# Reordering the end of the first layer's attention: last projection, butterfly rest and bias row

### What is the reference?

```python
x = _layernorm(x + _L0_attn_ref(x, ...), axis=-1)
x = _layernorm(x + _L0_ffn_ref(x, ...), axis=-1)

def _L0_ffn_ref(x, W_exp, b_exp, up_weights, up_bias, down_weights, W_con, b_con, down_bias):
    ...
    h = jnp.einsum('bsd,dh->bsh', x, W_exp) + b_exp
    h = butterfly(h, up_weights, D_HIDDEN)
    h = jax.nn.gelu(h + up_bias, approximate=False)
    h = butterfly(h, down_weights, D_HIDDEN)
    y = jnp.einsum('bsh,hd->bsd', h, W_con) + b_con
    return y + down_bias
```

### What was edited?

The bias row's parts 4 to 11 go from steps 0 to 3 to step 16, its last six from step 16 to step 18, both ahead of the jobs of their step. The join through DRAM goes behind the loads of the down weights. GpSimd leaves out its butterfly parts in steps 14 to 16 and runs the last six after its last scaling. The last projection `Y` stands ahead of the norm's transposes of groups 0 to 2 on TensorE.

```diff
-    row_parts = {-1: range(0, 4), U: range(2 * mats.ROW_STAGES, mats.PARTS)}
-    for m in range(4):
-        row_parts[m] = range(4 + 2 * m, 6 + 2 * m)
+    FIRST = 4
+    row_parts = {-1: range(0, FIRST), U: range(FIRST, 2 * mats.ROW_STAGES),
+                 STEPS: range(2 * mats.ROW_STAGES, mats.PARTS)}
...
             mats.load_bias(sp, k.dram)
+            mats.load_down(sp, k.dram)
             mats.join_row(sp)
-            mats.load_down(sp, k.dram)
...
-                upto = 8 + max(0, m) * (len(parts) - 8) // U
+                upto = 8 + m * (len(parts) - 8) // U if m < U - 2 else len(parts) if m > U else 0
                 for pass_, n in parts[done:upto]:
                     mats.ready(pool, pass_, n)
                     mats.part(g, own, pass_, n)
...
                     mm.then_inc(o_full, 1)
-                    if u == U - 1:
-                        for g in range(NG - 1):
-                            norm.tensor(pe, g)
                 for kind, tg in later[m]:
                     job(kind, tg)
...
                         mm.then_inc(t_full, 1)
+            for g in range(NG - 1):
+                norm.tensor(pe, g)
...
+                bias_row(m)
                 for kind, tg in jobs_at[m]:
                     if not of_act((kind, tg)):
                         take(kind, tg)
                         if kind == "Y":
                             dve.wait_ge(dve_took, done_by[kind, tg])
                             norm.vector_stats(own, tg)
-                bias_row(m)
                 if m == U:
-                    row.wait()
                     for g in range(NG - 1):
                         norm.vector_scale(dve, own, g)
+            row.wait()
             dve.wait_ge(norm.xn_ready, NG - 1)
```

### Where does the old version spend its time?

How to read it: one execution, slowest core, us unless ns; L and a number is a source line. 1 busy time by engine, 2 the same in 40 slices (tenths; PEclk the granted TensorE clock), 3 DMA queues, 4 the chain that set the end, 5 groups by cost and what they waited for, 6 DMA issues and landing times. The chain is left out here.

```text
span 2723.6 us, 52858 instructions
## 1 busy us (share of the span) xinstructions
PE 2487.5 (91%) x20724; PEld 1492.6 (55%) x20724; DVE 1810.0 (66%) x3337; ACT 1537.7 (56%) x2923; POOL 1258.7 (46%) x1640
## 2 busy tenths in 40 slices
PE   6867999999999999898898779998969999989998
PEld 4754577777777777576476423333532222227776
DVE  8984676776677667686587566664558888853333
ACT  5544566666666665576475545564125776764443
POOL 6761666666666666453243246663343333320000
PEclk8987999999999999999999889998988999999999
DMA  3101100010010000211011031000023000000000
GB/s 121 67 2 62 27 21 24 23 25 24 20 25 24 24 21 13 73 33 29 20 34 29 23 113 36 32 32 4 1 60 125 27 24 25 24 1 1 5 5 9
DMA packets 55914, 87.29 MB, mean 32 GB/s; under 512 B 18186, under 2 KB 26378, under 8 KB 54515
## 3 DMA queue, kind: packets, MB, share of 16 engines
q1 hardware_dynamic: 55668, 83.91, 10.6%
HBM read 46.32 MB, written 7.34 MB: 20 GB/s over the span
## 5 line engine op out<-in xcount | busy, mean ns | idle before, releaser
L1295 POOL TENSOR_TENSOR l_probs<-l_probs,l_row_inv 128x1024 f32<-128x1024 f32 x256 | 481.5, 1901 | 290.2 <-DVE l_row_inv L1406 290.2
L2594 ACT ACTIVATE l_probs_T<-bank 128x512 f32<-128x512 f32 (+3 forms) x896 | 439.4, 555 | 267.3 <-PE bank L2449 264.4
L2519 DVE TENSOR_REDUCE l_lowest<-bank 128x1 f32<-128x1024 f32 (+7 forms) x512 | 486.9, 984 | 154.8 <-PE bank L2431 83.0
L1418 DVE CUSTOM_DVE_ANT_0 l_probs<-bank,l_neg_bias 128x1024 f32<-128x1024 f32 x256 | 303.3, 1222 | 201.5 <-PE bank L1325 199.9
L1489 ACT COPY l_probsT<-bank 128x512 f32<-128x512 f32 x256 | 149.9, 586 | 297.9 <-PE bank L1342 297.9
L1479 ACT ACTIVATE l_probs<-l_probs,l_neg_max 128x1024 f32<-128x1024 f32 x256 | 292.6, 1146 | 13.1 <-DVE l_neg_max L1418 9.6
L2428 PE MATMUL bank<-l_k_rows,l_q_rows 72*128 72x512 bf16 (+2 forms) x896 | 270.8, 375 | 28.0 <-DMA l_q_rows<-l_parts_q 22.1
L2449 PE MATMUL bank<-l_q_rows,l_k_rows 120*128 120x512 bf16 (+3 forms) x896 | 261.4, 361 | 21.3 <-POOL l_q_rows L2354 18.4
L1342 PEld LDWEIGHTS bank<-ident,l_probs 128*128 128x128 f32 x2048 | 220.3, 141 | 102.3 <-POOL l_probs L1295 88.6
L1325 PE MATMUL bank<-l_k,l_q 64*128 64x512 f32 x1024 | 259.6, 626 | 11.4 <-DVEq L48 7.1
L2466 PE MATMUL bank<-l_probs_T,l_v_pair 128*32 128x512 f32 (+3 forms) x1792 | 251.3, 561 | 11.3 <-issue 4.3
(11 more groups left out here) (365 smaller groups left out, 4083.2 us busy)
## 6 DMA issues: line engine op xcount, KB each, us to landing
l_rot_across<-l_rot SPq DMA_DIRECT2D x256, 64.0 KB, 2.0
l_k_rows<-l_parts_k SPq DMA_DIRECT2D x64, 144.0 KB
l_q_rows<-l_parts_q SPq DMA_DIRECT2D x192, 48.0 KB
f1l_v_skewed<-f1l_v SPq DMA_DIRECT2D x64, 130.0 KB, 2.3
f_coef<-in_L_up_weights SPq DMA_DIRECT2D x3, 1536.0 KB, 12.5
f_coef<-in_L_down_weights SPq DMA_DIRECT2D x9, 512.0 KB, 5.7
f_w<-in_L_w SPq DMA_DIRECT2D x2, 2304.0 KB, 15.5
f1w_tab<-in_F_xpos SPq DMA_DIRECT2D x2, 1024.0 KB, 6.7
```

Of the source, the lines that this page charges most:

```text
L1295: nc.gpsimd.tensor_tensor(p, p, rinv[:, u:u + 1].broadcast_to([P, L]), ALU.mult).then_inc(p_full.sem, 1)
L1418: nc.vector.tensor_tensor_reduce(probs[:, n % RING, j, :], slots[j][:, :], nbias[:, odd, j, c0:c0 + L], 1.0, HUGE, ALU.add, ALU.min, nmax[ ...
L2519: v_.tensor_reduce(low[:, j, 0, qt:qt + 1], s_slot[place["scores", p, n] % 2][:, 0:seen(qt)], AX.X, ALU.min).then_inc(s_free, 1)
L2594: nc.scalar.activation(pT[:, slot_of(t - 1, n), c0:c1], ring[bank][:, c0 - half * 512:512], ACT.Exp, scale=-1.0).then_inc(e_full, 1)
```

### What were the times without the change?

| what | us |
|---|---|
| median of 3 runs | 2726.45 (2725.44 to 2728.88) |
| the profiled execution: its time | 2725.4 |
| its span in the profile | 2723.6 |
| VectorE busy in 100 to 140 us | 35.90 of 40 |
| TensorE busy in 100 to 140 us | 34.12 of 40 |
| GpSimd busy in 100 to 140 us | 30.44 of 40 |
| TensorE busy in 180 to 195 us, granted clock 0.61 | 8.26 of 15 |
| TensorE busy in 205 to 220 us, granted clock 0.89 | 15.00 of 15 |

### Faster or slower?

The edit hardly moved the run time (-0.19%).

The changed kernel takes 2721.11 us, median of 11 runs (2716.45 to 2727.14), against 2726.45 us of before, median of 11 (2724.33 to 2731.7): ratio 0.9981, 95% interval 0.9972 to 0.9990, or 5.3 us less (2.7 to 7.6 by the interval). The forecast was 2723.5 us with a range of 2718.5 to 2728.5; within 0.2% was named as the likeliest, and the ratio lies at the edge of that.

The account below looks back on a forecast made before the run. VectorE, busy almost without a gap, was taken to set the step through the first layer's attention. Steps -3.7, end of stage +0.3 and TensorE's clock +0.5 gave -2.9 us: 2723.5 us, range 2718.5 to 2728.5.

Parts of the forecast that it names:

- the end of the stage: First layer's attention after 176.9 us: last projection's addition starts near 202.4 against 202.13 before, +0.3 us.
- the clock: TensorE ahead of the feed-forward block: idle longer, so 0.5 us is added for its clock.
- The main cause: Steps 0 to 3, VectorE: the row's 12 small operations, each waiting for GpSimd, leave and take 11.0 us out.
- the cap on what comes back of the 11.0 us: Steps 0 to 3: TensorE's chain to the scores limits the gain to at most 4.4 us; 3.7 us counted.
- 3.2 us earlier: TensorE's chain from value copy through projections and transposes to the scores VectorE needs at 72.3: this much earlier, step by step.
- narrow operations 14.5: End of the stage: the 12 row operations beside GpSimd's last scaling and six deferred parts, about 14.5 us from 176.9.
- scalings 3.8: End of the stage: three norm scalings follow the 12 row operations, 3.8 us, hiding the row's trip through DRAM.
- wide stages 6.1: Ahead of the last projection's addition: three wide stages without GpSimd, about 0.68 us an operation, 6.1 us.
- 202.4: End of the stage: start of the last projection's addition, in us, against 202.13 before.
- the row's trip through DRAM: End of the stage: estimated 4.5 us, hidden by the three norm scalings.
- beside the path: End of the stage: TensorE's earlier projection and GpSimd's earlier scaling lie off the path that sets the last addition.
- The side on which it would have been slower: Wide row stages keep 5.2 us each: +9.5 us more, about 2733 us; slower given 0.09.

### Why was the prediction right in direction and too small?

The kernel became 5.3 us faster (0.9981, interval 0.9972 to 0.9990); the forecast said 2.9 us, and its range held the time. Between the trace of before and that of the change, the steps gave 5.1 us where 3.7 were forecast, the end of the stage gave 0.8 where a loss of 0.3 was forecast, and the clock took 1.2 where 0.5 were forecast. Besides, 1.8 us came from the start and 1.4 went missing in later stages, where both kernels have the same code. That the total came out inside the range is in part luck.

**The main cause, as forecast: the bias row's small operations left steps 0 to 3.** There VectorE had almost no gap, and twelve operations of 0.17 to 0.21 us each held it for 11.0 us, as they waited for GpSimd. They now stand behind the last softmax weights ("narrow" below: 8 partitions of 64 numbers), and the row's last nine operations ("wide": one partition of 512) behind the norm scalings. In the trace of the change steps 0 to 5 take 52.4 us instead of 57.5, and from step 6 to the last inverse weights the two kernels are alike (96.2 and 96.1 us). Four traces with these operations in the steps, whatever else was changed, took 57.5 to 60.0 us there, three without them 50.8 to 53.8; where two traces begin alike, within 0.25 us, the move gives 6.2 to 6.7 us. A pair of row products took 0.35 us with GpSimd idle and up to 3.46 us with GpSimd's scaling under way. The Trainium skill, in SBUF — State Buffer, section Who interferes with whom, states that a VectorE instruction with two inputs in SBUF contends with a GpSimd instruction that reads SBUF, for a port pair that is an exclusive lock. The 0.35 and 3.46 us agree with that.

**The step that failed: the cap on what comes back of the 11.0 us, "at most 4.4, I count 3.7".** The forecast let the scores of step 5 start 3.2 us earlier, added the 1.2 us that they had lain ready for VectorE, and took off 0.7 without a reason. The idea was right: once VectorE is freed, TensorE's chain from the value copy through query projection, ScalarE, key projection and transposes to the next scores sets the pace, and VectorE waited 1.96, 2.32 and 0.44 us for scores where it had not waited before. The size was off. I let the chain keep its length. From the end of VectorE's value copy to the end of the scores it took 11.25 us before and 10.22 after; its query projection took 1.13 us instead of 2.08, at a granted clock of 1.00 instead of 0.50, so at 2.4 GHz instead of 1.2, after an idle time of 1.19 us instead of 2.53. All four traces with the narrow operations in the steps have a chain of 10.6 to 12.0 us, the three without 9.2 to 10.2. Measured from step 0, the scores start 4.5 us earlier, not 3.2, and step 6 starts 5.1 us earlier, not 3.7; with the starts alike it is the 6.2 to 6.7 us above, beyond the cap of 4.4 either way. Why an earlier start makes the steps longer was not taken apart.

**The end of the stage: forecast +0.3 us, measured -0.8.** The forecast did not add up: narrow operations 14.5, scalings 3.8 and wide stages 6.1 make 24.4 us, so an addition near 201.3 and -0.8 us, where it went on with 202.4 and +0.3; the estimate of 4.5 us for the row's trip through DRAM, in place of the scalings, would make 202.0. Measured were 24.5 us, near the 24.4 by luck, as two of the terms were wrong. The narrow operations took 11.9 us from the last inverse weights, not 14.5, but the three groups of norm scalings behind them 6.7 us, not 3.8, since the first group of four still ran against GpSimd (4.12 us instead of 1.12). The trip through DRAM was hidden; with the row's move alone it took at most 3.6 us. The wide stages took 6.0 us, as forecast 6.1.

**What was not seen: the deferral of GpSimd's parts costs 2.7 us.** The change puts GpSimd's butterfly parts of steps 14 to 16 off until after its last softmax scaling. The forecast put GpSimd's earlier scaling beside the path, which was right, and its cost at nothing, which was wrong. With the parts where they were, the stretch from the last inverse weights to the last norm variance takes 23.9 us instead of 26.7 with the row moved, and 21.5 instead of 24.1 without. The cost lies in the first group of norm scalings, which met the last deferred parts: 4.12 us against 1.12 with the row moved, 3.83 against 1.12 without; the row's operations ahead of it took about as long either way (11.9 against 12.1 us, 15.5 against 15.7). In the total times the difference is 2.9 and 2.5 us, with overlapping intervals.

**The projection ahead of the transposes.** That it lies beside the path in the change is right: its result is there at 185.26 us and is added at 194.63. Alone, it took the kernel to 2719.9 us, since VectorE's 5.8 us wait for it goes (the stretch to the last norm variance takes 21.5 us instead of 27.4); with the row moved it adds nothing (23.9 us both ways). The row's operations have taken that wait's place. So the three parts don't add up: the row's move alone gave 2719.5 us, the change without the deferral 2718.2 us, the whole change 2721.1 us; the intervals of these three overlap.

**The clock: forecast +0.5 us, measured +1.2.** TensorE idles 8.0 us ahead of the feed-forward block, 2.9 before. Its first matmuls there took 1.83 us at a granted clock of 0.50 (1.2 GHz), instead of 1.02 at 1.00 (2.4 GHz), and in the stretch from the last variance to the first addition the granted clock is 0.80 instead of 0.88; the block's first addition comes 1.2 us later after the norm's variance. That the longer idle time is the reason, as forecast, is not shown: with the projection's place alone TensorE idled only 1.1 us there, and the stretch was the longest of all, 16.6 us at 0.79. All five other variants stand between 15.6 and 16.6 us, and what sets the cost stays open. The 0.5 us of the forecast rested on no measured row.

**The side on which it would have been slower**, wide stages at their old 5.2 us each, did not come: they took 2.0 us each, as nothing of GpSimd's ran beside them.

**Open.** The start, up to the first row maximum, varied by up to 5.8 us between traces with the same instructions (17.5 to 23.3 us), of which the row's first four parts, which stay there, make up to 5.3 (2.1 to 7.4 us). Later stages vary by a few: the trace of the row's move alone was 10.1 us ahead at the second layer's last softmax scaling (1103.3 against 1113.4 us) and 5.9 at the end. I can't tell what takes this lead back. The variants' order by total time is therefore not settled; their intervals overlap.

### What carries over to other kernels?

Where VectorE is the engine without gaps, count its tiny two-input operations by the GpSimd operations beside them, not by their size, and put them where GpSimd is idle. Work that is postponed on a quiet engine can meet the busy one at a worse place. When two parts of a change fill the same wait, only one of them pays.

### What did the runs show of the hardware?

With two inputs in SBUF, VectorE's operations took turns with GpSimd's: with GpSimd busy without a gap, VectorE got in the main one through for each GpSimd operation, at either size. With products and sums of 8 x 64, 0.17 to 0.21 us long, GpSimd kept its 1.27 us a sum, and VectorE's single sums took 1.2 to 1.8 us; with those of 1 x 512, 0.67 us long, GpSimd's sum took 1.6 us and its scaling 2.38 us instead of 1.93, and VectorE's pair 3.0 to 4.65 us. The norm's scaling of one 128 x 128 tile, with one tensor input, was caught too (5.62 us for four instead of 1.12), the row maxima, sums and reciprocals were not: a row sum took 1.21 us and a reciprocal of 128 x 80 numbers 0.65 us with GpSimd's scaling beside it or not.
